# First expert's low-rank term added to the up weights on the chip, side work at other slots

### Which function is being tuned?

```python
def make_fxp(x):
    c = CLIP_VAL - EPS
    x = jnp.clip(x, -c, c)
    return jnp.trunc(x * SCALE) / SCALE          # SCALE = 4096, CLIP_VAL = 8
...
def _expert_ffn(h, wi_w, wo_w, A, Bm):
    inter = jnp.einsum('bsd,fd->bsf', h, wi_w)
    lora = jnp.einsum('bsr,fr->bsf', jnp.einsum('bsd,rd->bsr', h, A), Bm)
    inter = jax.nn.relu(inter + lora)
    return jnp.einsum('bsf,df->bsd', inter, wo_w)
...
for k in range(top_k_values.shape[0]):
    A = jnp.take(lora_As, top_k_indices[k], axis=0)
    Bm = jnp.take(lora_Bs, top_k_indices[k], axis=0)
    out = out + top_k_values[k] * _expert_ffn(hidden_states, wi_w, wo_w, A, Bm)
...
x = x + _L0_attn_ref(_layernorm(x, axis=-1), ...)    # fixed point, 16 heads of 64
x = x + _L0_xattn_ref(_layernorm(x, axis=-1), ctx_512, ...)
x = x + _L0_ffn_ref(_layernorm(x, axis=-1), ...)
```

### What was edited?

The low-rank term of expert 0 is added to the dense up weights in the second group of the cross-attention stage, unrolled for that: in slots 3 to 6 TensorE multiplies A0 by B0 for one quarter of the up weights, ScalarE copies the product out of PSUM, GpSimd adds it to the raw weights, ScalarE makes their high part and GpSimd their low part. The product of L809 is gone from the feed-forward slots, and so are the high-part load and the earlier low part of the up weights. Low parts of the down weights move to groups 2 and 3. Norm statistics, moments and applies, the rounding of the self-attention's output, the bias and the additions of rows stand at other slots or other places within a slot; the context's first cast goes to GpSimd; the last projection of a group in self-attention is split in two; and in the first cross-attention slot the attention of the pair before comes ahead of k. The core of the diff:

```diff
+                        if k == 0:
+                            sp.wait_ge(g_la0, 1)
                         for j in range(3):
                             at = 32 * j + k * RANK
+                            if k == 0:
+                                sp.dma_start(la0_raw[at:at + RANK, :],
+                                             lora_A[bass.ds(expert, 1), :, :].rearrange("a r d -> (a r) d")).then_inc(ld_la0, 16)
...
             def a_slot(g, s, first=False):
+                if first and s == 4:
+                    inv_std(g + 1, scaled=True)
                 if not (first and s == 0):
                     a_weights(NP * g + s - 1, (s - 1) % 2)
-                if s == 4:
+                if not first and s == 2:
                     inv_std(g + 1, scaled=True)
                 if first and s == 5:
                     pool.wait_ge(ld_b, 16)
                     nc.gpsimd.tensor_scalar(bias_a[:, :], bias_a[:, :], FIX, 0.0, ALU.mult, ALU.add).then_inc(g_bias, 1)
                     pool.wait_ge(g_bias, 1)
-                if not first and s in (3, 4):
-                    a_biased(g, s - 3)
-                if not first and s in (5, 6):
-                    a_add_rows(g, s - 5)
+                if not first and s == 3:
+                    a_biased(g, 0)
+                    a_biased(g, 1)
+                if not first and s in (4, 5):
+                    a_add_rows(g, s - 4)
...
+            pool.wait_ge(ld_ctx, 16)
+            nc.gpsimd.tensor_copy(cT_hi[:, :], cT_raw[:, :]).then_inc(b_chi, 1)
+            pool.wait_ge(b_chi, 1)
+            minus_high(cT_lo, cT_raw, cT_hi, TOK).then_inc(b_clo, 1)
...
+            def merged_sum(c):
+
+                pool.wait_ge(m_out, c + 1)
+                kt, cols = merge_chunk(c)
+                w = cw_raw[:, kt, cols].rearrange("p a f -> p (a f)")
+                for col in range(0, TOK, STEP):
+                    i = nc.gpsimd.tensor_tensor(w[:, col:col + STEP], w[:, col:col + STEP], merge[:, col:col + STEP], ALU.add)
+                i.then_inc(m_sum, 1)
+
+            def merged_low(c):
+                pool.wait_ge(m_hi, c + 1)
+                kt, cols = merge_chunk(c)
+                lo, raw, hi = (w[:, kt, cols].rearrange("p a f -> p (a f)") for w in (cw_lo, cw_raw, cw_hi))
+                i = minus_high(lo, raw, hi, TOK)
+                if c % 2 == 1:
+                    i.then_inc(cw_done, 1)
+
+            def b_slot(g, s, first=False, merging=False):
                 if not (first and s == 0):
                     b_weights(NP * g + s - 1, (s - 1) % 2)
+                if s == 4:
+                    inv_std(G + g + 1)
                 if first and s in (3, 4):
                     a_biased(G, s - 3)
-                if first and s in (5, 6):
-                    a_add_rows(G, s - 5)
-                if s == 4:
-                    inv_std(G + g + 1)
+                if first and s in (5, 7):
+                    a_add_rows(G, (s - 5) // 2)
+                if s == 2 and not first and not merging:
+                    pool.wait_ge(ld_wd, 16)
+                    pool.wait_ge(lh_wd, 16)
+                    raw, hi, lo = (w[:, bass.ds(g, 1), :].rearrange("p a f -> p (a f)") for w in (cw_raw, cw_hi, cw_lo))
+                    minus_high(lo, raw, hi, F).then_inc(cw_done, 1)
                 if s in (0, 1):
                     b_add_bias(g, s)
                 if not first and s in (4, 5):
                     b_add_rows(g, s - 4)
+                if merging:
+                    if s == 0:
+                        pool.wait_ge(ld_lb, 16 * 6)
+                        pool.wait_ge(g_lb, 2)
+                        nc.gpsimd.tensor_copy(lb1T[:, :], lb_raw[:, :]).then_inc(g_lb, 1)
+                    if s == 1:
+                        pool.wait_ge(g_lb, 3)
+                        pool.wait_ge(b_xb, 4)
+                        for c in range(0, F, STEP):
+                            i = nc.gpsimd.tensor_tensor(lb1T[64:96, c:c + STEP], lb_raw[64:96, c:c + STEP],
+                                                        lb1T[64:96, c:c + STEP].bitcast(F32), ALU.subtract)
+                        i.then_inc(g_lb, 1)
+                        pool.wait_ge(g_lb, 4)
+                    if s == 2:
+                        nc.gpsimd.tensor_scalar(lb2T[:, :], lb1T[:, :].bitcast(F32), lora_sign[:, 0:1], 0.0, ALU.mult,
+                                                ALU.add).then_inc(g_lb, 1)
+                    if s in (3, 4, 5, 6):
+                        merged_sum(s - 3)
+                    if s in (4, 5, 6, 7):
+                        merged_low(s - 4)
...
+            def b_merge(c):
+
+                if c == 0:
+                    pe.wait_ge(g_la0, 3)
+                    pe.wait_ge(g_lb, 4)
+                kt, half = c // 2, c % 2
+                pe.matmul(pT_ps[0][:, :], la0[:, kt * P:(kt + 1) * P], lb1T[:, half * TOK:(half + 1) * TOK],
+                          start=True, stop=True).then_inc(m_mm, 1)
+
+            def b_slot(g, s, first=False, drain=False, merging=False):
                 n = NP * g + s
                 lagged = not (first and s < LAG) and not (drain and s >= LAG)
 
                 def transposes():
+                    if merging and s in (4, 5, 6, 7):
+                        pe.wait_ge(m_out, s - 3)
...
+                    if merging and s in (3, 4, 5, 6):
+                        wait(pe, b_pT, n - LAG + 1)
+                        b_merge(s - 3)
                     b_block(g, s, "k")
-                attend()
+                if not (first and s == 0):
...
                     u = up_ps[s % 4]
                     for kt in range(KD):
-                        split3(u[:, :], [w[:, kt, s * P:(s + 1) * P] for w in (wi_hi, wi_lo)],
-                               [t[:, kt, :] for t in (xnT_hi, xnT_lo)], kt == 0, False)
-                    wait(pe, c_tlo, g + 1)
-                    pe.matmul(u[:, :], lb1T[:, s * P:(s + 1) * P], lowT[:, :], start=False, stop=True).then_inc(c_u, 1)
+                        last = split3(u[:, :], [w[:, kt, s * P:(s + 1) * P] for w in (wi_hi, wi_lo)],
+                                      [t[:, kt, :] for t in (xnT_hi, xnT_lo)], kt == 0, kt == KD - 1)
+                    last.then_inc(c_u, 1)
 
                 if not drain and s > 0:
                     up()
@@ -816,6 +872,8 @@
 
                     p = (s - 1) % NF
                     wait(pe, c_g0, n)
+                    if s == 1:
+                        wait(pe, c_tlo, g + 1)
...
+            def merged_high(c):
+                act.wait_ge(m_sum, c + 1)
+                kt, half = c // 2, c % 2
+                nc.scalar.copy(cw_hi[:, kt, half * TOK:(half + 1) * TOK],
+                               cw_raw[:, kt, half * TOK:(half + 1) * TOK]).then_inc(m_hi, 1)
...
+                    act.wait_ge(m_mm, s - 2)
+                    wait(act, m_sum, s - 3)
+                    nc.scalar.copy(merge[:, :], pT_ps[0][:, :]).then_inc(m_out, 1)
...
-                if s in (2, 3):
-                    norm_stats(g + 1, (g + 1) % G, (0, 1) if s == 2 else (2, 3))
-                if s == 4:
-                    norm_moments()
-                if s in (5, 6):
-                    norm_apply(g + 1, (g + 1) % G, (ln_T, 2 * g + 2), (0, 1) if s == 5 else (2, 3))
-                if not first and s in (4, 6):
-                    round_y(g, (s - 4) // 2)
+                stats_at, apply_at = (2, 5) if first else (1, 3)
+                if s in (stats_at, stats_at + 1):
+                    norm_stats(g + 1, (g + 1) % G, (0, 1) if s == stats_at else (2, 3))
+                if s in (apply_at, 6):
+                    norm_apply(g + 1, (g + 1) % G, (ln_T, 2 * g + 2), (0, 1) if s == apply_at else (2, 3))
+                if not first and s in (4, 5):
+                    round_y(g, s - 4)
...
-                if first and s in (4, 6):
-                    round_y(G, (s - 4) // 2)
...
+                    if s == 1 and not first:
+                        dve.wait_ge(a_x, 2 * G + 2)
+                    if s in (1, 3):
+                        norm_stats(G + g + 1, (g + 1) % G, (0, 1) if s == 1 else (2, 3))
+                    if s == 4:
+                        norm_moments()
+                    if s in (5, 6):
+                        norm_apply(G + g + 1, (g + 1) % G, (ln_T, 2 * (G + g) + 2), (0, 1) if s == 5 else (2, 3))
+                    if first and s in (4, 7):
+                        round_y(G, (s - 4) // 3)
                     b_k_rows(g, s)
...
-                if not drain and s in (1, 3):
-                    norm_stats(G + g + 1, (g + 1) % G, (0, 1) if s == 1 else (2, 3))
-                if not drain and s in (5, 6):
-                    norm_apply(G + g + 1, (g + 1) % G, (ln_T, 2 * (G + g) + 2), (0, 1) if s == 5 else (2, 3))
-                if first and s == 7:
-                    wait(dve, a_x, 2 * G + 2)
```

(125 more changed lines are left out.)

6 lines of the change are left out of this document (3 added, 3 removed).

### What did one profiled run look like?

The page is one execution under the profiler, slowest core; times in us unless marked ns, Lnnn a source line. Parts: engine busy times, 40 slices in busy tenths (PEclk is TensorE's granted clock), DMA queues, the critical chain, the costliest instruction groups (busy, mean ns, idle before and its releaser), DMA issues.

```text
span 693.9 us, 16376 instructions
## 1 busy us (share of the span) xinstructions
PE 658.0 (95%) x5375; PEld 560.3 (81%) x5375; DVE 518.9 (75%) x1041; ACT 417.9 (60%) x1461; POOL 369.2 (53%) x769
## 2 busy tenths in 40 slices
PE   8799999999999999899799999999999989999997
PEld 4688888888888888677687887888888878888886
DVE  5888788878887888755577777767777757777785
ACT  3588788778877887765455555554556433433432
POOL 5995375867586757767798553436354432000010
PEclk9999999999999999999899999999999999999999
DMA  8944000000000000331000000000000000000000
GB/s 238 399 155 165 1 2 1 3 0 0 0 0 0 0 0 0 136 122 32 10 1 17 2 1 16 0 0 0 0 0 0 0 1 1 1 31 30 0 30 31
DMA packets 10445, 24.81 MB, mean 36 GB/s; under 512 B 1603, under 2 KB 5955, under 8 KB 9379
## 3 DMA queue, kind: packets, MB, share of 16 engines
q1 hardware_dynamic: 7954, 14.85, 6.4%
q0 software_dynamic: 2016, 8.91, 3.6%
q10 hardware_dynamic: 432, 0.52, 0.2%
HBM read 22.18 MB, written 2.10 MB: 35 GB/s over the span
## 4 chain that ended last, share of the span: by engine, by line
PE 76%; DVE 11%; ACT 6%; issue 5%; POOL 1%; DVEq 0%; ACTq 0%; POOLq 0%
PE bank L527 19%; PE bank L528 16%; PE bank L529 16%; PE bank L592 5%; PE bank L712 5%; PE bank L615 3%; PE bank L724 3%; PE bank L700 3%; DVE mx L1216 2%; PE bank L581 2%; PE bank L545 1%; DVE ri L1091 1%; PE bank L534 1%; DVE v_sb L1191 1%; DVE aT_sb L1227 1%
## 5 line engine op out<-in xcount | busy, mean ns | idle before, releaser
L419 POOL TENSOR_SCALAR p_f<-e_sb,rsum 128x128 f32<-128x128 f32 x256 | 92.8, 386 | 108.7 <-DVE rsum L1247 107.8
L334 POOL TENSOR_SCALAR p_int<-e_sb,rsc 128x128 int16<-128x128 f32 x256 | 108.5, 444 | 6.3 <-issue 5.9
L982 ACT ACTIVATE e_sb<-bank,neg_max 128x128 f32<-128x128 f32 x256 | 90.2, 382 | 15.4 <-DVE neg_max L1220 15.2
L892 ACT ACTIVATE e_sb<-si 128x128 f32<-128x128 int16 x256 | 76.1, 314 | 0.7 <-DVE si L1176 0.7
L1091 DVE SCALAR_TENSOR_TENSOR ri<-sgn,bank 128x512 int16<-128x512 bf16 x96 | 63.0, 682 | 17.1 <-ACT sgn L877 16.8
L877 ACT ACTIVATE sgn<-bank 128x512 bf16<-128x512 f32 x96 | 54.5, 606 | 35.0 <-PE bank L529 34.9
L968 ACT COPY q_sb<-bank 128x512 f32<-128x512 f32 x32 | 18.8, 587 | 64.7 <-PE bank L529 64.7
L982 ACT ACTIVATION_READ_ACCUMULATOR e_sb<-bank,neg_max 128x1 f32 x256 | 56.6, 221 | 0.0
L315 POOL TENSOR_SCALAR veps<-mv 128x4 f32<-128x4 f32 x13 | 5.7, 435 | 89.2 <-DVE mv L1058 88.7
L527 PE MATMUL bank<-xnT_hi,wqk_lo 128*128 128x512 f32 x128 | 52.8, 412 | 0.0
L892 ACT ACTIVATION_READ_ACCUMULATOR e_sb<-si 128x1 f32 x256 | 52.5, 205 | 0.0
(11 more groups left out here) (157 smaller groups left out, 2237.1 us busy)
## 6 DMA issues: line engine op xcount, KB each, us to landing
wB_raw<-in_wB SPq DMA_DIRECT2D x1, 3072.0 KB, 13.8
wB_hi<-in_wB POOLq DMA_DIRECT2D x1, 3072.0 KB, 11.4
wqk_raw<-in_wqk SPq DMA_DIRECT2D x8, 256.0 KB, 6.2
out<-x_sb SPq DMA_DIRECT2D x8, 256.0 KB, 2.3
wqk_hi<-in_wqk POOLq DMA_DIRECT2D x7, 256.0 KB, 7.9
x_sb<-in_x SPq DMA_DIRECT2D x3, 512.0 KB, 19.3
wp_raw<-in_wp SPq DMA_DIRECT2D x1, 1024.0 KB, 13.6
wp_hi<-in_wp POOLq DMA_DIRECT2D x1, 1024.0 KB, 8.3
```

The source lines that it names most:

```text
L334: i = nc.gpsimd.tensor_scalar(p_int[:, half, t, :], e_sb[:, half, t, :], rsc[:, half, t:t + 1], -0.5, ALU.mult, ALU.add)
L419: i = nc.gpsimd.tensor_scalar(p_f[:, half, t, :], e_sb[:, half, t, :], rsum[:, half, t:t + 1], 0.0, ALU.mult, ALU.add)
L892: last = nc.scalar.activation(e_sb[:, half, t, :], si[:, i, j * P:(j + 1) * P], ACT.Exp, scale=1.0 / FIX, accum_out=sums[:, t:t + 1])
L982: last = nc.scalar.activation(e_sb[:, (s - 1) % 2, t, :], s_ps[hh][:, (t % 4) * P:(t % 4 + 1) * P], ACT.Exp, bias=neg_max[:, t:t + 1], sca ...
```

### How long did it take before?

| | before |
|---|---|
| median of 3 runs (range) | 699.67 us (696.39 to 702.87) |
| the profiled execution: time / span | 695.7 us / 693.9 us |
| TensorE busy | 658.0 us (95%) |
| VectorE busy | 518.9 us (75%) |
| ScalarE busy | 417.9 us (60%) |
| GpSimd busy | 369.2 us (53%) |
| chain that ended last | TensorE 76%, VectorE 11%, ScalarE 6%, issue 5% |

### Did it help?

New time over old: 0.970, so faster.

The changed kernel took 677.5 us (median of 4 runs, 676.2 to 680.41), beside 700.65 us (696.39 to 702.87) for the kernel before: a ratio of 0.970, 95% interval 0.9663 to 0.9737 (the medians alone give 0.967).

A forecast was written before the change was run, and what follows sets the result against it. Bound: TensorE itself in feed-forward; TensorE and VectorE taking turns through one bank in cross-attention. Sum: 699.7 - 7.4 - 5 + 1.5 - 2 = 686.8 us; expected 687, range 679 to 696.

The forecast's parts named there:

- The removed products on a packed TensorE: Feed-forward stage: 32 first-expert products leave a packed TensorE, at 0.23 us each, 7.4 us less.
- Norm work in the idle time before the k copy: Cross-attention: statistics and applies moved into VectorE's idle time before k_sb, at most 11.7 us, counted as 5 us less.
- The merge: Merging cross-attention group: four added products of 512 columns, ScalarE copies and a wait of transposes, 1.5 us more.
- The way in which the forecast could have come out slower: Merging group: GpSimd load and serial chain hold eight slots 1.5 us each; transition loses 5 us; 709 us; slower chance 0.07.
- The transition: Between the attentions: moved roundings and context cast, where TensorE idles 5.3 of 40 us at clock 0.91, perhaps 2 us less.

### Why the prediction had the direction right and the size too small

The kernel got faster by about 3%, 677.5 us against 699.67 to 700.65; 687 us was forecast, with a range that began at 679, so the time lies 1.5 us under it. The main cause is two things of nearly the same size, with a third close behind: a product less in 32 up blocks (6.9 us), no more stall of VectorE in the fifth slot of cross-attention (5.5 to 6 us), and norm work moved into VectorE's idle time (some 5 us). The terms of the forecast, one by one:

- The removed products on a packed TensorE, 7.4 us at 0.23 us each: right. The feed-forward stage shrank by 6.9 us, and with one product more in each up block again the kernel took 684.87 us, 7.4 more, with groups of 29.06 us again instead of 27.22. A recorded duration of 0.39 us would have forecast 12.5 us. The Trainium skill ("TensorE: Matmul & The Clock Gate", Back-to-back issue gap) puts a lone product of N columns N / 2.4 + 2.5 ns apart from the next, an estimate of 216 ns for 512 columns, and also states about 131 ns sustained; the 0.23 us of this case's products, each with its weight load, bears out the first and not the second.
- Norm work in the idle time before the k copy, 5 us: right in place and size. A slot with statistics went from 8.24 to 7.51 us. With the work back at the end of a slot, the kernel took 682.57 us, 5.1 more, and the last two groups 1.7 to 1.8 us each more.
- The merge, 1.5 us: right in kind, too small. Without product, copy and sum the merging group takes 62.60 us instead of 64.82, so it costs 2.2 us. It ate what that group gained otherwise, so it stands at 64.8 us before and after. The way in which the forecast could have come out slower, that the serial chain of product, copy and sum holds every slot of the group up by 1.5 us, did not happen. Three slots lost 0.2 to 0.3 us, about the spacing of the merge's own product. One lost 1.5 us (9.03 us), and there VectorE's norm apply took 2.86 us instead of 0.77 while GpSimd made its sum and low part; that the one slowed the other is likely by the times and not shown.
- The transition, 2 us: this step failed in its size. It was booked as a diffuse gain from the idle 5.3 of 40 us and the clock of 0.91, but both were one event. In VectorE's list the rounding of the last self-attention rows stood ahead of the fifth slot's maxima and waited 3.2 us for GpSimd (3.79 us where it was put back); TensorE then idled 4.2 us, and its granted clock fell to 0.50 in the following 5 us, so the next slot took 10.14 us too. With only this rounding moved in the kernel before, its ratio was 0.9888 and the group took 5.5 us less; with only this put back in the changed kernel, the time was 683.3 us, 5.8 more. So 2 us was booked for what is worth 5.5 to 6. The Trainium skill ("TensorE: Matmul & The Clock Gate", What's actually happening) describes a gate that lets idle time bring the array down to 1.2 GHz; the trace agrees, 0.50 right behind a gap of 3.3 to 4.2 us. VectorE and TensorE of the kernel before at the stall, and the window behind it:

```profile
...
321.78 0.67 DVE L1191 COPY v_sb<-bank 128x512 f32<-128x512 f32 x1
...
329.75 0.69 DVE L1132 SCALAR_TENSOR_TENSOR zi<-raw_b,near 128x512 int16<-128x512 f32 x1 [3.22 <-POOL near L349]
...
333.81 0.65 DVE L1191 COPY v_sb<-bank 128x512 f32<-128x512 f32 x1
...
343.95 0.68 DVE L1191 COPY v_sb<-bank 128x512 f32<-128x512 f32 x1
...
```

```profile
...
334.51 0.79 PE L527 MATMUL bank<-cT_hi,wB_lo 128*128 128x512 f32 x1 [4.18 <-DVE v_sb L1191]
...
```

```profile
...
335.00:340.00 5.00, 5.00 (x35) 3.70 (x34) 1.49 (x3) 0.59 (x1) 2.70 (x8) 0.50 0.01 3
...
```

- Nothing was booked for self-attention, and it gave 0.75 to 0.8 us in each of three groups, 2.3 us. Its respaced side work wasn't the reason: with that put back the kernel took 677.21 us and the groups 69.7 us. It was the split of each group's last projection: TensorE's wait ahead of the last v rows is 1.02 us in the kernel before and 0.31 both in the changed kernel and with only the side work put back. The first group came out 0.8 us shorter, its later start taken off, which is within its spread.

The parts, in us: 6.9 + 6.5 (first cross group) + 2.9 (last two cross groups) + 3.2 (self-attention) = 19.5, the distance of the two profiled executions. The forecast's terms sum to 12.9, and what it fell short by is in the main the transition's stall and the self-attention. That the medians lie 23 us apart is not explained by the trace: the first self-attention group alone took between 65.2 and 70.4 us in executions with the same code there.

The transition still has a wait that the change made new: TensorE stands 3.8 us for the context's low part, which GpSimd makes behind a scaling of 3.41 us; the window of 40 us around it has a granted clock of 0.96. The kernel before waited 2.2 us at this passage, for VectorE's oT_lo. What another place for that cast would bring was not tried.

### What carries over to other kernels?

Where two engines take turns through one bank, look at the idle time ahead of each copy and put side work of that length there: it then costs nothing (a slot of 7.51 us with and without it), while the same work between two links of the chain can cost all of its length (8.24 us). When a window shows idle time and a lower clock together, follow it to the single operation that waited ahead of the chain in an in-order list, and count the slower slots behind the gap as part of its price. Price a product removed from a packed TensorE by the distance of two starts and not by its recorded duration.

### What did the runs show of the hardware that was not expected?

One gap of 3.3 us in TensorE's work was followed by a window of 5 us at a granted clock of 0.50 and one at 0.84; the slot behind the gap took 10.08 us instead of 7.56, so it cost 2.5 us on top of the wait. Two norm applies on VectorE (128x256 each) took 2.86 us where GpSimd made a sum and a low part of 128x512 at the same time, and 0.77 us in the same slot without the sum. The first self-attention group, while weights are loaded and split, varied by 5 us between executions whose code was the same there (65.2 to 70.4 us), and is the largest source of spread that the traces show.
